# Band inputs and first products of the next group placed in the last steps of the old one; gathers, sums and routing spread over the steps of attention

## What was changed

In steps 13 to 16 of a group the four `r_mm` of the next group are done, one a step, into `misc` (before: two PSUM banks in turn, in the stage between). Six `qk` (before: four) and two `e_mm` stand in steps 16 and 17. `combine` moves from the end of the stage between groups to steps 2, 4, 6 and 8; its gathers go to a buffer of their own, which is also that of the normalised tokens for `t_turn`, and are issued one a step. `t_turn` moves from step 4 to 11, the second projection from step 11 to 12 and the third from 15 to 14. The routing of the second mixture begins at step 2 (at 7 in the last group), and `place` is dealt out over several steps: over 11 to 14 in the third group and 16 and 17 in the last one, where it stood whole in step 17. The scatters of the second mixture's first eight blocks move from ahead of the last group into its steps. `step_uses` and the order of `NORMS` follow.

```diff
-X_STEP, BX_STEP, BR_STEP, PX_STEP = 4, 8, 10, 16
-Z_STEPS = (7, 11, 15)
+X_STEP = 11
+Z_STEPS = (7, 12, 14)
+R_STEPS = (13, 14, 15, 16)
+
+
+def route_step(g):
+
...
+    if _g + 1 < NGROUP:
+        USES += [("e", _g + 1, q) for q in (2, 3)]
     USES.append(("z", _g, 3))
-    if _g + 1 < NGROUP:
-        USES += [("e", _g + 1, q) for q in range(4)]
...
-        xn = sb("xn", [P, 8, D])
+        xn, xn_t = sb("xn", [P, 8, D]), sb("xn_t", [P, NBLK, D])
+        gx = xn_t[:, :, :].rearrange("p (b k) d -> p b k d", b=2)
...
+            def gather_next(g, i):
+                if i == 0:
+                    pool.wait_ge(misc_full, USE["t", g - 1] + 1)
+                elif i >= 4 and i % 2 == 0:
+                    pool.wait_ge(comb, 4 * g + i // 2 - 1)
+                gather_one(1, 4 * g + i // 2, i % 2)
 
             def attention(g):
+                o = route_step(g)
                 for p in range(NP):
-                    if p == 2 and g + 1 < NGROUP:
+                    if g + 1 < NGROUP and p in range(2, 18, 2):
+                        gather_next(g + 1, p // 2 - 1)
+                    if g == NGROUP - 1 and p % 2 == 0:
+                        scatter_next(p // 2)
+                    if p == 2 * X_STEP - 5 and g + 1 < NGROUP:
                         rstd_of(f"t{g + 1}")
-                    if p == 8 and g >= 1:
+                    if p == 2 * o + 2 and g >= 1:
                         rstd_of(f"x{3 + g}")
...
             def r_out(g, q):
-                act.wait_ge(rs_full, g * 4 + q + 1)
-                nc.scalar.activation(rs[:, q, :], ptb[q % 2][:, :], ACT.Identity,
+                if g:
+                    act.wait_ge(misc_full, USE["rs", g, q] + 1)
+                else:
+                    act.wait_ge(rs_full, q + 1)
+                nc.scalar.activation(rs[:, q, :], (misc if g else ptb[q % 2])[:, :], ACT.Identity,
                                      bias=bias[:, BR + q:BR + q + 1]).then_inc(rs_hi, 1)
...
+            def qkv_next(g):
+
+                e_out(g, 2)
+                e_out(g, 3)
+                for i in (8, 9, 12, 13):
+                    qk_out(g, i)
...
+                    if s >= NQ and g + 1 < NGROUP:
+                        qk_out(g + 1, 4 * (s - NQ))
+                        qk_out(g + 1, 4 * (s - NQ) + 1)
+                    if s in R_STEPS and g + 1 < NGROUP:
+                        r_out(g + 1, R_STEPS.index(s))
+                    if s == NQ and g + 1 < NGROUP:
+                        e_out(g + 1, 0)
...
+                    if s == NQ + 1 and g + 1 < NGROUP:
+                        e_out(g + 1, 1)
...
-                v.scalar_tensor_tensor(rs[rows_, q, :], ptb[q % 2][rows_, :], bias[rows_, BR + q:BR + q + 1],
-                                       rs[rows_, q, :].bitcast(F32), ALU.add, ALU.subtract).then_inc(rs_lo, 1)
+                ins = v.scalar_tensor_tensor(rs[rows_, q, :], (misc if g else ptb[q % 2])[rows_, :], bias[rows_, BR + q:BR + q + 1],
+                                             rs[rows_, q, :].bitcast(F32), ALU.add, ALU.subtract)
+                ins.then_inc(rs_lo, 1)
+                if g:
+                    dve.wait_ge(rs_lo, g * 4 + q + 1)
+                    v.memset(gate[:, 3:4], 0.0).then_inc(misc_done, 1)
...
+            def qkv_next(g):
...
-                if g + 1 < NGROUP:
-                    for b in range(4 * g + 4, 4 * g + 8):
-                        combine(0, b)
+                z_add(g - 1, 3)
+                for i in (10, 11, 14, 15):
+                    qk_out(g, i)
...
-                        if s == 0 and g + 1 < NGROUP:
+                        if s in (2, 4, 6, 8) and g + 1 < NGROUP:
+                            combine(0, 4 * g + 3 + s // 2)
+                        if s == 8 and g + 1 < NGROUP:
                             dve.wait_ge(comb, 4 * g + 8)
                             stats(f"t{g + 1}")
-                        if s == 3 and g >= 1:
+                        if s == o and g >= 1:
                             dve.wait_ge(z_added, g)
                             stats(f"x{3 + g}")
-                        if g >= 1 and BR_STEP < s < BR_STEP + 4:
+                        if g >= 1 and o + 5 <= s < o + 8:
                             first = (4, 7, 10, RT + 1)
-                            route_b(1 + g, range(first[s - BR_STEP - 1], first[s - BR_STEP]))
-                    if s == NQ + 1 and g + 1 < NGROUP:
+                            route_b(1 + g, range(first[s - o - 5], first[s - o - 4]))
+                    if s == NQ and g + 1 < NGROUP:
                         qk_out(g + 1, 2)
                         qk_out(g + 1, 3)
-                    if s == PX_STEP + 1 and g >= 2:
-                        place(g)
+                    if s in R_STEPS and g + 1 < NGROUP:
+                        r_out(g + 1, R_STEPS.index(s))
+                    if g == 2 and o + 9 <= s < o + 13:
+                        first = (2, 8, 14, 19, PX + 1)
+                        place(2, range(first[s - o - 9], first[s - o - 8]))
+                    if g == 3 and s >= NQ:
+                        first = (2, 14, PX + 1)
+                        place(3, range(first[s - NQ], first[s - NQ + 1]))
...
-                three(ptb[q % 2][:, :], r_hi[:, q, :], r_lo[:, q, :], xh[:, :], xl[:, :]).then_inc(rs_full, 1)
...
+                three((misc if g else ptb[q % 2])[:, :], r_hi[:, q, :], r_lo[:, q, :], xh[:, :], xl[:, :]).then_inc(misc_full if g else rs_full, 1)
...
+            def qkv_next(g):
+
+                e_mm(g, 2)
                 qk(g, 6)
+                e_mm(g, 3)
                 qk(g, 7)
-                if g:
...
+                project(g - 1, 3)
+                for i in range(8, NQK):
                     qk(g, i)
...
+                    if s >= NQ and g + 1 < NGROUP:
+                        qk(g + 1, 4 * (s - NQ))
+                        qk(g + 1, 4 * (s - NQ) + 1)
                     if s >= LAG:
...
                     if s < NQ:
                         scores(g, s)
-                    elif g + 1 < NGROUP:
-                        qk(g + 1, 2 * (s - NQ))
+                    elif s == NQ and g + 1 < NGROUP:
+                        qk(g + 1, 2)
                     if s >= LAG:
                         av(g, p0)
                     if s + 4 < NQ and late(g, s):
                         e_mm(g, s + 4)
-                    if s >= NQ and g + 1 < NGROUP:
-                        qk(g + 1, 2 * (s - NQ) + 1)
+                    if s == NQ and g + 1 < NGROUP:
+                        qk(g + 1, 3)
                     if s >= LAG:
                         av(g, p0 + 1)
+                    if s in R_STEPS and g + 1 < NGROUP:
+                        r_mm(g + 1, R_STEPS.index(s))
+                    if s >= NQ and g + 1 < NGROUP:
+                        e_mm(g + 1, s - NQ)
...
```

More of the change, by code:

```diff
@@ L87, in step_uses @@
         extra.append(("z", g, Z_STEPS.index(s)))
-    if s == BX_STEP and g >= 1:
+    if s == o + 3 and g >= 1:
         extra.append(("x", 3 + g))
-    if s == BR_STEP and g >= 1:
+    if s == o + 4 and g >= 1:
         extra.append(("r", 3 + g))
-    if s == PX_STEP and g >= 2:
+    if s == o + 8 and g >= 2:
         extra.append(("p", g))
@@ L233, in norm_bufs, with head_col @@
                     b[:, 32:36], b[:, 36:40], b[:, 40:44], b[:, 44:48])
-        nmx, sums, rsum = sb("nmx", [P, NH]), sb("sums", [P, NH]), sb("rsum", [P, NH])
+        nmx, sums, rsum = sb("nmx", [P, NH // 2]), sb("sums", [P, NH // 2]), sb("rsum", [P, NH // 2])
+        def head_col(n, size=1):
+            return slice(n % (NH // 2), n % (NH // 2) + size)
         lg, mx, dl, ex = sb("lg", [P, NBLK, E]), sb("mx", [P, NBLK]), sb("dl", [P, NBLK, E]), sb("ex", [P, NBLK, E])
@@ L328, in macaron @@
         px_link = [sem(f"px_link{r}") for r in range(NSEG)]
-        scat = [sem(f"scattered{r}") for r in range(NSEG)]
+        scat, scat_late = [sem(f"scattered{r}") for r in range(NSEG)], sem("scattered2_late")
         xin_full = [sem(f"xin_full{i}") for i in range(4)]
@@ L370, in load_rows @@
                 if m in P0:
-                    sp.wait_ge(scat[r], 32 * SEGS[r][1])
+                    if r == 2:
+                        sp.wait_ge(scat_late, 32 * NBLK)
+                    sp.wait_ge(scat[r], 32 * (NBLK if r == 2 else SEGS[r][1]))
                 if m == RUN2[0]:
@@ L517, in rstd_of, with scatter @@
                 nc.gpsimd.tensor_tensor(nmr, nmean, rstd, ALU.mult).then_inc(nmr_ready, 1)
-            def scatter(r, b, after=None):
+            def scatter(r, b, rows, after=None):
                 b0, nb, buf = SEGS[r]
                 src = xn_pro[:, b, :] if r < 2 else xn[:, b % 8, :]
-                for k in range(2):
+                for k in rows:
                     if after is not None:
@@ L526, in scatter @@
                     nc.gpsimd.indirect_dma_start(out=xs[buf], out_offset=bass.IndirectOffsetOnAxis(ap=idx[:, k, b:b + 1], axis=0),
```

(151 more changed lines are left out.)

41 lines of the change are left out of this document (21 added, 20 removed).

## What the kernel has to compute

```python
def block(x):
    x = x + 0.5 * ffn(layernorm(x))      # 8 experts, the best 2 of each token, SiLU gate, M = 256
    x = x + attention(layernorm(x))
    return x + 0.5 * ffn(layernorm(x))

def attention(X):                        # 16 heads of 64, each token sees the 128 before it and itself
    Q, K, V = heads(X @ Wq + bq), heads(X @ Wk), heads(X @ Wv)
    R = heads(X @ Wr + br)               # 10 numbers a head and token
    extra = einsum('bhtn,ntp->bhtp', R, D)   # D[n, t, p] = b_nd[n, t - p]: a learned band
    logits = Q K^T / sqrt(64) + causal mask + extra
    return softmax(logits) V @ Wproj + bproj
```

## Where the time went without the edit

| quantity | before |
|---|---|
| time, median of 3 runs | 665.54 us |
| the profiled execution's own time | 663.89 us |
| its span | 662.1 us |
| mean granted TensorE clock | 0.944 |
| TensorE matmuls busy | 561.7 us (85%) |
| VectorE busy | 446.4 us (67%) |
| ScalarE busy | 362.6 us (55%) |
| GpSimd busy | 295.9 us (45%) |

### Profiler output for the unedited kernel

How to read it: one execution, slowest core, us unless ns; L and a number is a source line. 1 busy time by engine, 2 the same in 40 slices (tenths; PEclk the granted TensorE clock), 3 DMA queues, 4 the chain that set the end, 5 groups by cost and what they waited for, 6 DMA issues and landing times.

```text
span 662.1 us, 13323 instructions
## 1 busy us (share of the span) xinstructions
PE 561.7 (85%) x3993; PEld 436.4 (66%) x3993; DVE 446.4 (67%) x1599; ACT 362.6 (55%) x1028; POOL 295.9 (45%) x346
## 2 busy tenths in 40 slices
PE   4767799988999989998979998968999789996880
PEld 3536688865677766676756676746777578785660
DVE  5775568757877538868538868545868758863662
ACT  5353466644876447764537865425775447553440
POOL 6455345032655344554334653264644331245504
PEclk9877899999999989999989999989999979996985
DMA  8543373237766047663047662027766013232332
GB/s 281 189 144 114 99 234 101 61 108 209 202 189 179 1 118 205 177 193 107 5 131 204 188 184 88 1 76 218 215 172 180 8 34 89 81 109 77 99 89 67
DMA packets 112581, 86.48 MB, mean 131 GB/s; under 512 B 8640, under 2 KB 109024, under 8 KB 112512
## 3 DMA queue, kind: packets, MB, share of 16 engines
q1 hardware_dynamic: 108416, 77.23, 40.9%
q0 software_dynamic: 4096, 8.40, 4.4%
HBM read 50.97 MB, written 34.64 MB: 129 GB/s over the span
## 4 chain that ended last, share of the span: by engine, by line
PE 39%; DVE 17%; issue 12%; ACT 8%; POOL 2%; DMA 1%; another core or an unknown queue 1%; POOLq 0%; DVEq 0%; SPq 0%; ACTq 0%
PE bank L1566 6%; ACT work L828 5%; PE bank L1556 5%; PE bank L1577 4%; DVE work L1171 3%; PE bank L1547 3%; PE bank L1327 3%; PE bank L1325 2%; PE bank L1326 2%; DVE work L1200 2%; PE bank L1475 1%; PE bank L1416 1%; PE bank L1419 1%; PE bank L1431 1%; ACT es L759 1%
## 5 line engine op out<-in xcount | busy, mean ns | idle before, releaser
L576 POOL TENSOR_TENSOR work<-work,rsum 128x512 f32<-128x512 f32 x128 | 132.2, 1042 | 156.4 <-DVE rsum L1175 146.5
L828 ACT ACTIVATE work<-work,nmx 128x256 f32<-128x256 f32 x256 | 127.2, 499 | 75.7 <-DVE nmx L1200 49.8
L1171 DVE COPY work<-bank 128x512 f32<-128x512 f32 x128 | 86.7, 682 | 34.3 <-PE bank L1556 34.1
L1200 DVE CUSTOM_DVE_ANT_0 work<-bank,wide 128x256 f32<-128x256 f32 x256 | 93.0, 419 | 4.2 <-issue 3.8
L1566 PE MATMUL bank<-work,vt 128*64 128x128 f32 x1024 | 77.6, 282 | 11.2 <-DVE work L1171 10.7
L1566 PEld LDWEIGHTS bank<-work,vt 128*64 128x64 f32 x1024 | 54.0, 136 | 42.5 <-issue 22.3
L1547 PE MATMUL bank<-kt,qt 64*128 64x256 f32 x512 | 72.6, 402 | 4.5 <-DVE qt L1121 4.5
L1556 PE MATMUL bank<-ident,work 128*128 128x128 f32 x512 | 69.8, 278 | 1.3 <-DVE vt L1165 1.3
L1556 PEld LDWEIGHTS bank<-ident,work 128*128 128x128 f32 x512 | 55.9, 141 | 10.3 <-issue 3.8
L526 POOL DMA_INDIRECT xs<-xn,idx x32 | 31.0, 969 | 68.1 <-PE bank L1419 30.9
L1547 PEld LDWEIGHTS bank<-kt,qt 64*128 64x128 f32 x512 | 44.3, 186 | 21.6 <-issue 18.6
(11 more groups left out here) (223 smaller groups left out, 1285.3 us busy)
## 6 DMA issues: line engine op xcount, KB each, us to landing
wide<-skew SPq DMA_DIRECT2D x64, 512.0 KB, 4.9
skew<-es SPq DMA_DIRECT2D x64, 256.0 KB
es<-xs SPq DMA_DIRECT2D x47, 128.0 KB
ys<-work SPq DMA_DIRECT2D x47, 128.0 KB
skew<-kt SPq DMA_DIRECT2D x4, 512.0 KB
xs<-work SPq DMA_DIRECT2D x1, 1984.0 KB
xs<-work SPq DMA_DIRECT2D x2, 960.0 KB, 7.9
x<-in_L_attn_X SPq DMA_DIRECT2D x4, 256.0 KB, 4.1
```

The source lines that it names most:

```text
L576: nc.gpsimd.tensor_tensor(pn_s[p % 4].rearrange("p (h c) -> p h c", h=2), ex_s[p % 4].rearrange("p (h c) -> p h c", h=2), ri, ALU.mult).th ...
L828: nc.scalar.activation(ex_s[n // 2 % 4][:, 256 * (i % 2):256 * (i % 2) + 256], lg_s[i], ACT.Exp, bias=nmx[:, n:n + 1], scale=-1.0, accum_o ...
L1171: v.tensor_copy(pt_s[p % 2], ptb[p % 2][:, :]).then_inc(pt_done, 1)
L1200: v.tensor_tensor_reduce(out=lg_s[i], in0=bank[2 * (s % 2) + i % 2][:, 256 * (i // 2):256 * (i // 2) + 256], in1=wide[:, s % 4, 256 * i:25 ...
```

## Timing with the edit

Run time went up by 9.4%.

The changed kernel took 728.12 us (median of 10 runs, 720.19 to 730.55), the kernel before 663.74 us on the same chip: ratio 1.094, 95% interval 1.089 to 1.098. The change made it slower by 9%.

What follows compares the result with a forecast made beforehand. Between groups TensorE was taken to set the end, only its idle time being savable. Gains of 18.5 and 6.5 us, less 12 us of stalls and 5 us of VectorE work (25 less 17), gave 8 us gained: 657 us, range 645 to 669.

Steps and rivals of the forecast that it cites:

- two new stalls in TensorE: Steps 13 to 16: projection waits 2.5 us for `r_out`, band product behind the last `r_out` 1.4 us; 12 us in three groups.
- 11 us won by the earlier band products: Each of three group changes: 1.9 us of TensorE idle before the first band product, 1.8 us of slowed matmuls and read-out waits.
- its way to the slower side: New stalls slow the clock and crowded steps 5 to 9 and 11 to 14 show all VectorE work: near 671 us.
- The placement (`place`) out of the change from the third group to the fourth: Third to fourth group: `place` stands whole ahead of `r_out`, 427.21 to 433.69 us; moving it saves 6.5 us.
- The sums out of the stage between groups: Between groups: eight `combine` halves hold VectorE ahead of the next first scores; moving them saves 2.5 us at each of three changes.
- the half price of the sums in the steps: In the steps: perhaps half of the sums' VectorE time shows, a quarter of `place`'s; 5 us for both.

## Looking back

### Why the prediction was wrong

It forecast 657 us, within 645 to 669; the changed kernel took 728 us.

**The main cause is a wait that the prediction has no term for.** It took the sums over the first mixture's results (`combine`) as VectorE work of 2.5 us a group that would cost about half of that once dealt over steps 2 to 8. It didn't ask when the rows would land. Before, all eight gathers of a group were issued ahead of its steps: ahead of the second group the last of them at 239.24 us, and the first sum began at 249.02. In the change each sum stands in the step in which GpSimd issues its second gather: in the first group's step 2 that gather was issued at 167.53 us, VectorE came to the sum at 169.31 us and the rows landed at 172.82. VectorE waited 29.2 us in 12 such places, all its later work of the step waited behind the sum, and TensorE stood idle and then ran slowed, at a mean granted clock of 0.83 to 0.90 over steps 2 to 9, against 1.00 before. Steps 2 to 9 of the first three groups grew from 96.5 to 151.6 us. With nothing but the gathers issued one step earlier these fell to 119.3 us and the kernel to 693.7 us; with gathers and sums put back whole they took 104.7 us and the kernel 682.2 us. So 34 of the 64 us are the wait and what follows from it, as one edit takes them away (29 us where the band inputs had been put back as well). What these steps then still have over the kernel before is 14.6 us for the gathers and sums in the steps, and 8.2 us in the second and third group, where the routing now begins at step 2. The Trainium skill's page "DMA: Bandwidth & Descriptors", in its section on the anatomy of a DMA on GpSimd's path, puts a fixed 2.0 us on every such transfer, most of it for the receipt of the write. The trace agrees that a gather isn't there when issued, but has it at 2.5 to 6.3 us from issue to landing in the 12 places, 5.3 us in the place above, where the core's DMA engines were 94% busy. In the places with 4.2 us and more these engines were 60 to 94% busy, in those with 2.9 us and less 11 to 40%; no run set the traffic apart as the cause.

**The second cause was named, but priced far too low.** The prediction put the band inputs (`r_mm`) in steps 13 to 16 at two new stalls in TensorE, 2.5 us ahead of the projection and 1.4 us ahead of the first band product, 12 us in three groups; against that it set 11 us won by the earlier band products (1.9 us of idle TensorE and 1.8 us of slowed matmuls and read-outs at each change of group), so that this part came to about nothing. The two stalls are there, at 2.46 and 1.70 us in the first group. Not counted was what VectorE's half of the write-out does to its own next work: it stands at the end of each of these steps and waits 1.39 us for ScalarE, and the next step's copies, for which TensorE waits (1.19 us more in the same step), stand behind it. Nor was the clock, which the prediction had only as its way to the slower side: after the stall the projection took 2.65 us in place of 1.95, the transposes behind it 1.92 in place of 1.04, at a granted clock of 0.70 and 0.50 in place of 1.00. With the band inputs, the first band products and the key products alone put back, the stretch from step 12 to the next group fell from 153.8 to 125.7 us and the kernel to 698.5 us: 28 us in that stretch, where the sum had about 1. With the gathers earlier or the sums put back as well, the same part was worth 24 and 22 us of the time.

**Of the gains, the placement came out about as forecast, the others did not.** The placement (`place`) out of the change from the third group to the fourth was to bring 6.5 us; with band inputs, gathers and sums as before and the placement moved, step 12 to the next group took 6.6 us less there (43.2 us against 49.7), in which smaller pieces that also moved have a share. The sums out of the stage between groups were to bring 2.5 us at each of three changes of group. But no sums stood ahead of the fourth group in the kernel before; the rows headed "second to third group" are of the change from the first group to the second (222 to 252 us), and the forecast took them for all three. At the two changes that had sums, the next group's first score addition came 2.8 and 2.5 us earlier without them, with the band inputs in the stage in both kernels; yet the next two steps then took 1.2 us longer each time, as TensorE was at the values of the new group: from its first scores in step 0 to those in step 2 it took 10.6 us with the sums in the stage and without. So the forecast took for the critical path a delay that was in part hidden. What was left, 1.6 and 1.3 us, is about the drop of another idle time, the one of TensorE ahead of the first band product, which the prediction meant to win by earlier band products: with the band products in the stage as before it was 0.5 us with gathers and sums in the steps, and 2.0 and 1.9 us with these put back too. At the third change, which has no gathers, it was 0.5 us in the kernel before already. GpSimd was issuing the gathers at that time and the sums came later, so the gathers are the likely cause; no run moved them alone.

And the half price of the sums in the steps (some 4 us) was too low even without the wait: with the gathers early enough, the kernel with the sums in the steps took 693.7 us, 11.5 us more than with them put back.

**The rest of the change weighs nothing that the runs show.** With both parts put back, and routing, placement, token transposes and scatters left as the change has them, the kernel took 659.8 us, 0.997 of the kernel before (0.993 to 1.001). Its steps 2 to 9 are 8.5 us longer than before, its steps 10 and 11 2.6 us and its stretch from step 12 on 6.3 us shorter.

Within the second cause, how much is VectorE's wait, how much the claim of the one bank and how much the clock was not taken apart by a run; only the three together are shown.

### What to carry to other kernels

When a consumer is moved into a loop's steps, move its producer's issue a measured landing time ahead of it, and write that time into the sum: on an engine whose program is in order, a wait for a transfer is charged to all that stands behind it, here to VectorE's copies and through them to TensorE. One step of lead, with the same work in the same steps, was worth 34 us. And work whose result can be written out only behind the step's last exponentials, in a bank that others claim, was no free filler here, though TensorE had idle time: its two write-outs, one on ScalarE and then one on VectorE, held back VectorE's next step and the next user of the bank, and putting it back was worth 30 us. Last, before work is moved off an engine to win its time, see whether another engine is busy meanwhile: here TensorE was at the values while VectorE did the sums.

### What was not expected of the hardware

The second half of `combine`, with two operands in SBUF, took 0.35 us in the kernel before and in the changed one, but 1.05 us in all 12 places of the kernel with earlier gathers. There it begins 0.14 us after a GpSimd product of 1.04 us, and ends 0.15 us after it (173.02 to 174.07 us against 172.88 to 173.92): VectorE was held until GpSimd had done. The Trainium skill's page "SBUF — State Buffer", in its section on the two separate sides, says that a VectorE operation with two SBUF inputs and a GpSimd operation that reads SBUF hold a shared pair of ports exclusively, and that the later one blocks fully; the trace agrees, with 1.05 us for 0.35. So taking away one wait set VectorE against GpSimd for 8.4 us that the changed kernel, waiting for its rows, had mostly missed: there the first half met a product in 4 of its 12 places (0.41 to 1.01 us), the second in none.
